# Expert tiles written out, pads stored by two queues, unread products in the passage, one operation per search step

**Profile.** One profiled execution on the slowest core, in us unless ns is written; L12 is line 12 of the kernel. 1 busy time (PEld: TensorE's weight loads), 2 busy tenths in 40 slices (PEclk: granted clock), 3 DMA queues, 4 the chain that ended last, 5 costly groups with the idle time before them and its releaser, 6 DMA issues.

```text
span 948.2 us, 18285 instructions
## 1 busy us (share of the span) xinstructions
PE 750.4 (79%) x5366; PEld 460.2 (49%) x5367; DVE 585.9 (62%) x2086; ACT 444.6 (47%) x1091; POOL 364.9 (38%) x461
## 2 busy tenths in 40 slices
PE   3679999999999999861599999636767677787783
PEld 1234454545454545331599999613434223455462
DVE  6677787878787887446333333235564488878721
ACT  2016665656575666740466666413554301343431
POOL 6003333626363544654000000167775301245474
PEclk8559999999999999995799999856887888889897
DMA  3651434343444332013122222213324411111120
GB/s 98 126 119 50 92 73 89 99 84 104 81 103 84 90 88 62 19 43 95 54 64 66 65 62 66 72 56 95 105 68 133 170 56 45 52 60 54 43 67 28
DMA packets 77532, 73.05 MB, mean 77 GB/s; under 512 B 15556, under 2 KB 65480, under 8 KB 77288
## 3 DMA queue, kind: packets, MB, share of 16 engines
q1 hardware_dynamic: 65294, 55.73, 22.8%
q0 software_dynamic: 6656, 14.69, 5.1%
q10 hardware_dynamic: 5514, 1.79, 1.3%
HBM read 47.40 MB, written 24.77 MB: 76 GB/s over the span
## 4 chain that ended last, share of the span: by engine, by line
PE 51%; DVE 26%; POOL 8%; issue 6%; ACT 4%; DMA 4%; SPq 1%; ACTq 0%; POOLq 0%; DVEq 0%
PE bank L709 8%; PE bank L875 7%; PE bank L884 7%; PE bank L658 7%; DVE M L1703 4%; PE bank L682 4%; DVE arena L2068 4%; POOL arena L1531 4%; PE bank L1035 3%; PE bank L659 2%; DVE M L1704 2%; DVE M L1701 1%; DMA arena<-k_dram 1%; PE bank L718 1%; DVE M L1707 1%
## 5 line engine op out<-in xcount | busy, mean ns | idle before, releaser
L1186 ACT ACTIVATE arena<-bank 128x512 f32<-128x512 f32 x320 | 188.1, 599 | 126.0 <-PE bank L682 123.6
L658 PE MATMUL bank<-arena 96*128 96x384 bf16 (+3 forms) x512 | 145.0, 323 | 41.2 <-DMA arena<-k_dram 16.4
L1480 POOL TENSOR_SCALAR_AFFINE_SELECT arena<-arena 128x512 f32<-128x512 f32 (+1 forms) x160 | 83.5, 543 | 192.5 <-ACT arena L1186 192.1
L1531 POOL DMA_INDIRECT arena<-ys_dram,yrow x64 | 61.5, 961 | 177.0 <-DMA ys_dram<-arena 159.4
L1701 DVE TENSOR_REDUCE M<-bank 128x1 f32<-128x512 f32 x128 | 87.5, 688 | 61.6 <-PE bank L659 60.2
L682 PE MATMUL bank<-arena 128*128 128x384 bf16 (+3 forms) x512 | 122.3, 301 | 3.8 <-ACT arena L1186 3.4
L658 PEld LDWEIGHTS bank<-arena 96*128 96x128 bf16 x512 | 52.0, 101 | 129.2 <-issue 43.4
L1244 ACT ACTIVATE arena<-bank,arena 128x128 f32<-128x128 f32 x288 | 82.1, 367 | 48.5 <-PE bank L875 48.4
L659 PE MATMUL bank<-mask_a,identb 128*128 128x128 bf16 x512 | 102.8, 232 | 0.0
L709 PE MATMUL bank<-arena,Vaug 128*32 128x512 f32 (+3 forms) x1024 | 94.9, 444 | 0.0
L875 PE MATMUL bank<-arena 128*128 128x128 f32 x576 | 80.1, 283 | 0.1
(11 more groups left out here) (274 smaller groups left out, 1341.9 us busy)
## 6 DMA issues: line engine op xcount, KB each, us to landing
arena<-q_dram SPq DMA_DIRECT2D x96, 64.0 KB
arena<-k_dram SPq DMA_DIRECT2D x84, 64.0 KB
arena<-xs_dram SPq DMA_DIRECT2D x72, 64.0 KB, 1.7
ys_dram<-arena SPq DMA_DIRECT2D x72, 64.0 KB, 1.6
xn_dram<-arena SPq DMA_DIRECT2D x8, 512.0 KB, 3.4
q_dram<-arena SPq DMA_DIRECT2D x24, 128.0 KB, 1.7
k_dram<-arena SPq DMA_DIRECT2D x24, 128.0 KB, 1.8
arena<-key_dram SPq DMA_DIRECT2D x12, 256.0 KB, 3.6
```

What stands on the lines that cost most here:

```text
L658: mm(bk[:, cols:cols + w], QP[buf][0:MROW, h, t * P:(t + 1) * P], KP[buf][0:MROW, h, 0:w], start=True, stop=False)
L1186: A(PR[:, q % 2, k, :], bank[2 + u % 2][:], ACT.Exp, scale=SCALE).then_inc(exps_ready, 1)
L1480: last = g.affine_select(out=x, in_=x, compare_op=ALU.is_ge, fill=0.0, base=0, pattern=[[0, int(x.shape[1])], [1, P]], channel_multiplier=-1)
L1531: g.indirect_dma_start(Y[b % 3][i][:, t, :], None, ys_dram, bass.IndirectOffsetOnAxis(ap=yrow[:, b * T + t, i:i + 1], axis=0)).then_inc(ro ...
```

**Old kernel.**

| what | before |
|---|---|
| median of 3 runs | 953.7 us (949.77 to 954.64) |
| profiled execution, its own time | 950.01 us |
| span in its profile | 948.2 us |
| TensorE busy (matmul) | 750.4 us, 79% |
| VectorE busy | 585.9 us, 62% |
| ScalarE busy | 444.6 us, 47% |
| GpSimd busy | 364.9 us, 38% |
| mean granted TensorE clock | 0.887 of full speed |

**Computes.**

```python
x = norm(x + attention(x))                    # 16 heads of 8, causal
logits = x @ Wg                               # 8 experts, the 2 best per token
y = sum over the 2: gate * (gelu(x @ W1[e] + b1[e]) @ W2[e] + b2[e])   # 128 -> 512 -> 128
x = norm(x + y)
x = norm(x + low_rank_mixer(x))               # running sums over the tokens
# balanced assignment: expert e takes the 512 best of the tokens still free
for e in range(8):
    idx_e = top_k(where(taken, -inf, norm(x) @ centroid[e]), 512); taken[idx_e] = True
x = norm(x + routed expert network(x))
```

**Change tried.**

- The expert tiles are no longer loops of four tiles: all 72 are written out on every engine, and the row buffers `XS` are four.
- The pads are stored as soon as the last ranks are known, ahead of the table, four by SyncE's queue and four by ScalarE's. ScalarE's queue also takes the constants of the later stages, and ScalarE does one gelu on a dummy column in the passage.
- `rsqrt(8)` on GpSimd goes ahead of the last two scatters of sequence 6. The last head products of sequence 7 go to another bank and no longer wait for sequence 6's ranks.
- TensorE does 8, 16 and 20 products of 512 columns in the passage that nobody reads. VectorE copies the first four tiles' weights ahead of computing the rows that are gathered later.
- A search round's two operations that form the next threshold become one: the sums have a 17th column that is always reached, and the steps, with the old threshold's part in column 17, are multiplied by the comparison and summed.

```diff
-        XS = [at("XS", [D]) for i in range(2)]
+        XS = [at("XS", [D]) for i in range(4)]
...
+        def store_pads(eng, experts):
+            eng.wait_ge(pads_wanted, 1)
+            eng.wait_ge(small_cleared, 1)
+            for e in experts:
+                row = eng.value_load(padi[0:1, e:e + 1], min_val=0, max_val=E * STRIDE - P)
+                eng.dma_start(xs_dram[bass.ds(row, P), :], zeros[:]).then_inc(pads_stored, 16)
...
+            store_pads(sp, range(E // 2))
             sp.wait_ge(table_ready, 1)
-            for e in range(E):
-                row = sp.value_load(padi[0:1, e:e + 1], min_val=0, max_val=E * STRIDE - P)
-                sp.dma_start(xs_dram[bass.ds(row, P), :], zeros[:]).then_inc(pads_stored, 16)
             for buf in range(2):
                 sp.wait_ge(rows_scattered[buf], 16 * NT)
             sp.wait_ge(pads_stored, 16 * E)
...
-            with sp.Fori(0, TILES // 2 - 3) as i:
...
+            for j in range(4):
+                load_slots(j)
+            for j in range(TILES):
+                if j + 4 < TILES:
+                    load_slots(j + 4)
+                store_slots(j)
...
-            tokens_first(7, 3, bA)
+            tokens_first(7, 3, bank[0])
...
+            keep_clock(bank[1], 8)
+            x1_transpose(7, 1)
+            gate_logits(7)
             ranks(7)
+            keep_clock(bank[1], 16)
             pe.wait_ge(mixer_weights, 1)
             pe.wait_ge(table_ready, 1)
             pe.wait_ge(slots_ready, B)
+            keep_clock(bank[1], 20)
...
-            with pe.Fori(0, TILES // 4 - 1) as i:
...
+            for j in range(TILES):
+                if j + 2 < TILES:
+                    slot_transpose(j + 2)
+                if j + 1 < TILES:
+                    up(j + 1)
+                down(j)
...
+            A(junk[:, 4:5], half[:, 0:1], ACT.Gelu_apprx_tanh)
+            store_pads(act, range(E // 2, E))
...
-            scatter(6, 0)
+            scatter(6, 0, (0, 1, 2))
             rsqrt(8)
+            scatter(6, 0, (3,))
             scatter(7, 1)
...
-                    mm(count_bank(n)[:, 0:WAYS], acc[:, 0:1].to_broadcast([P, P]), way[:], start=True, stop=True).then_inc(totals_ready, 1)
+                    mm(count_bank(n)[:, 0:WAYS + 1], acc[:, 0:1].to_broadcast([P, P]), way[:], start=True, stop=True).then_inc(totals_ready, 1)
...
                     if n:
-                        mark(v.tensor_tensor(ahead, thr, kdelta[:, d:d + 1], ALU.add))
+                        mark(v.tensor_tensor(steps[:, row, WAYS:WAYS + 1], thr, kdelta[:, d:d + 1], ALU.add))
+                    moved = state["n"]
                     meanwhile(n)
                     dve.wait_ge(totals_ready, rounds[0])
-                    link(v.tensor_scalar(reached, count_bank(n + rounds[1])[:, 0:WAYS], want, 0.0, ALU.is_ge, ALU.add, accum_out=nsel))
-                    link(v.scalar_tensor_tensor(thr if n + 1 < len(digits) else result, nsel, size,
-                                                ahead if n else kstep[:, 1, d + 1:d + 2], ALU.mult, ALU.add))
+                    dve.wait_ge(dve_step, moved)
+                    link(v.scalar_tensor_tensor(reached, count_bank(n + rounds[1])[:, 0:WAYS + 1], want, steps[:, row, :], ALU.is_ge, ALU.mult,
+                                                accum_out=thr if n + 1 < len(digits) else result))
```

More of the change, by code:

```diff
@@ L74, in sequence_stack_kernel @@
         ebase = sb("ebase", [P, E])
-        kstep = sb("kstep", [P, 2, len(DIGITS)])
+        kstep = sb("kstep", [P, len(DIGITS)])
         kdelta = sb("kdelta", [P, len(DIGITS)])
-        way = sb("way", [P, WAYS], bf16)
+        way = sb("way", [P, WAYS + 1], bf16)
         lane = sb("lane", [P, 1])
@@ L220, in sequence_stack_kernel @@
         later_col = at("later_col", [NT], bf16)
+        steps = at("steps", [len(DIGITS) + 1, WAYS + 1])
         col_step = at("col_step", [2], bf16)
@@ L243, in sequence_stack_kernel @@
         scratch = at("scratch", [S], bf16)
-        ahead = at("ahead", [1])
         thr = at("thr", [1])
         acc = at("acc", [2], bf16)
-        nsel = at("nsel", [1])
         th = at("th", [2])
@@ L250, in sequence_stack_kernel @@
         above = at("above", [1])
-        reached = at("reached", [WAYS])
+        reached = at("reached", [WAYS + 1])
         below = at("below", [WAYS])
@@ L336, in sequence_stack_kernel @@
         table_ready = sem("table_ready")
+        pads_wanted = sem("pads_wanted")
         pads_stored = sem("pads_stored")
@@ L417, in sequence_stack_kernel @@
         x1_loaded = [sem(f"x1_loaded{buf}") for buf in range(2)]
-        slots_loaded = [sem(f"slots_loaded{buf}") for buf in range(2)]
+        slots_loaded = [sem(f"slots_loaded{buf}") for buf in range(4)]
         slots_stored = [sem(f"slots_stored{buf}") for buf in range(2)]
@@ L550, in _ @@
             sp.dma_start(x1_dram[7, :, :, :], Xb[1][:]).then_inc(x1_saved[1], 16)
[L553 to L557, removed]
+            store_pads(sp, range(E // 2))
             sp.wait_ge(table_ready, 1)
-            sp.wait_ge(small_cleared, 1)
-            for e in range(E):
-                row = sp.value_load(padi[0:1, e:e + 1], min_val=0, max_val=E * STRIDE - P)
-                sp.dma_start(xs_dram[bass.ds(row, P), :], zeros[:]).then_inc(pads_stored, 16)
             for buf in range(2):
@@ L566, in _, with load_slots, store_slots @@
             sp.wait_ge(pads_stored, 16 * E)
[L568 to L574, removed]
-                sp.wait_ge(tile_out_ready, j + 1)
[L576 to L584, removed]
-            with sp.Fori(0, TILES // 2 - 3) as i:
[L586 to L591, removed]
+            def load_slots(j):
+                if j >= 4:
+                    sp.wait_ge(slots_turned, j - 3)
+                row = sp.value_load(tableb[0:1, 0, j:j + 1], min_val=0, max_val=E * STRIDE - P)
+                sp.dma_start(XS[j % 4], xs_dram[bass.ds(row, P), :]).then_inc(slots_loaded[j % 4], 16)
+            def store_slots(j):
+                sp.wait_ge(tile_out_ready, j + 1)
+                sp.dma_start(ys_dram[j * P:(j + 1) * P, :], YS[j % 2]).then_inc(slots_stored[j % 2], 16)
+            for j in range(4):
[4 more added lines that the diff above has]
+                store_slots(j)
             for buf in range(2):
@@ L639, in _, with keep_clock @@
             mm, tr = nc.tensor.matmul, nc.tensor.transpose
+            def keep_clock(bk, n):
+                for i in range(n):
+                    mm(bk[:], onesb[:], identb[:].rearrange("p (o d) -> p o d", o=1).to_broadcast([P, T, D]), start=True, stop=True)
             def project_qk(n, buf):
@@ L844, in _ @@
                 pv(7, 1, 3, part)
+            tokens_first(7, 3, bank[0])
             pe.wait_ge(slots_ready, 7)
-            tokens_first(7, 3, bA)
             att_transpose(7)
             out_project(7)
-            x1_transpose(7, 1)
-            gate_logits(7)
             pe.wait_ge(ucat_ready, 1)
@@ L860, in _, with slot_transpose, up, down @@
             pe.wait_ge(slots_ready, B)
-            def slot_transpose(j, buf, first=False):
-                pe.wait_ge(slots_loaded[buf], 8 * (j - buf) + 16)
-                if not first:
+            keep_clock(bank[1], 20)
+            def slot_transpose(j):
+                pe.wait_ge(slots_loaded[j % 4], 16 * (j // 4 + 1))
+                if j >= 2:
                     pe.wait_ge(slots_copied, j - 1)
-                tr(bank[6 + buf][:, 0:P], XS[buf], identf[:]).then_inc(slots_turned, 1)
-            def up(j, buf, ring, first=False):
+                tr(bank[6 + j % 2][:, 0:P], XS[j % 4], identf[:]).then_inc(slots_turned, 1)
+            def up(j):
                 pe.wait_ge(slots_copied, j + 1)
                 pe.wait_ge(own_ready, j + 1)
-                if not first:
+                if j >= 2:
                     pe.wait_ge(gelu_ready, j - 1)
                 for f in range(FC):
-                    last = mm(bank[buf][:, f * P:(f + 1) * P], own[ring][:, f * P:(f + 1) * P], XST[buf], start=True, stop=True)
+                    last = mm(bank[j % 2][:, f * P:(f + 1) * P], own[j % 4][:, f * P:(f + 1) * P], XST[j % 2], start=True, stop=True)
                 last.then_inc(hidden_ready, 1)
-            def down(j, buf, first=False):
-                e = pe.value_load(tableb[0:1, 1, bass.ds(j, 1)], min_val=0, max_val=E - 1)
+            def down(j):
+                e = pe.value_load(tableb[0:1, 1, j:j + 1], min_val=0, max_val=E - 1)
                 pe.wait_ge(gelu_ready, j + 1)
-                if not first:
+                if j >= 2:
                     pe.wait_ge(tile_out_ready, j - 1)
                 for f in range(FC):
-                    last = mm(bank[2 + buf][:, 0:D], HT[buf][:, f * P:(f + 1) * P], w2[:, bass.ds(e, 1), f, :].rearrange("p o d -> p (o d)"),
+                    last = mm(bank[2 + j % 2][:, 0:D], HT[j % 2][:, f * P:(f + 1) * P], w2[:, bass.ds(e, 1), f, :].rearrange("p o d -> p (o d)"),
```

(112 more changed lines are left out.)

**After the run.** Run time went down by 1.4%.

The changed kernel takes 940.57 us (median of 4 runs, 935.24 to 943.40) against 951.74 us before: a ratio of 0.9864, with a 95% interval of 0.9832 to 0.9895. That is 11 us less, where 27 were forecast. Measured again beside the experiments it took 932.96 us against 953.22, a ratio of 0.9754 (0.9705 to 0.9803).

What follows compares the result with a forecast made beforehand. The prediction took the passage as bounded by pads, then the last scatter, the expert tiles by TensorE, and most search rounds by VectorE's chain. It summed 9 + 8 + 10 = 27 us, 953.7 to 927 us, range 916 to 941.

Steps and rivals of the forecast that it cites:

- The passage: Stage before the expert tiles: with pads stored earlier, the last scatter ends the wait; 9 us with the first tiles' gain.
- The first tiles: Start of the expert tiles: unread products and the early gelu should save 1 to 2 us, within the passage's 9.
- The tiles: Expert tiles, bounded by TensorE: written out, 72 tiles gain up to 0.15 us each, counted as 8 of 10.8 us.
- The search: Search rounds, mostly bounded by VectorE's chain: 57 of 77 rounds become 0.17 us shorter each, 10 us.
- The rival: Expert tiles: written-out code fetched anew makes tiles take 2.5 us, losing 33 us, to 968 us; chance of slower 0.06.

**Why the prediction held in part.**

The kernel became faster by 11 us, and by 20 in a second measurement (ratios 0.9864, interval 0.9832 to 0.9895, and 0.9754, interval 0.9705 to 0.9803); 27 were forecast. The gain has two sources: the expert tiles started 7.3 us earlier in the span, and the search took 7.9 us less. Of the 16 us that are missing in the first measurement, the largest part, 7.4, was lost in the expert tiles to a new wait, and 5.2 behind the search. Written out, a tile takes TensorE 1.90 us where the loops averaged 2.04. But at 12 of the 72 tiles TensorE stood waiting for rows: a packet of the written-out code was fetched in the time of their load, which then took 2.4 to 3.0 us instead of 1.7, and each load goes out only 2.2 us before its rows are wanted. With loads issued one tile earlier, and nothing else changed, these waits were gone; the tile stage fell from 148.1 to 140.8 us, and the kernel took 925.8.

- **The passage, forecast 9 us, measured 7.3.** That the pads ended the wait, and that behind them the last scatter would end it, was right. That it landed at 449.9 us, where 450 was forecast, is partly luck: it started 3.8 us earlier and not 2.5, and took 4.0 us to land where the forecast allowed 2.8. The 460.9 us that the prediction took for the landing of the first tile's rows were the second's; the first transpose stood at 459.9. With the pads stored late again the way from the last scatter to the first transpose was 10.5 us, against 6.6 with the change and 10.2 before, so 3 to 4 us are the pads'. Putting the last rsqrt ahead of two scatters gave its 2.5: it started at 426.7, after six scatters, and at 429.8 before, after eight; 0.5 of the 3.0 between lay ahead of these scatters. The Trainium skill, in "DMA: Bandwidth & Descriptors", section "Issuing engines are not separate DMA queues", says that issuing from several engines at once saves only the time that the sequencer needs to issue. The trace agrees: eight pads from one queue were issued over 8.1 us (441.9 to 450.0), four and four from two queues over 4.1 (437.6 to 441.7).
- **The first tiles, forecast 1 to 2 us of these 9 by unread products and an early gelu in the passage: missed.** The last twenty unread products ran from 443.1 to 447.5 us, and then TensorE waited 5.1 us for the rows. The granted clock was 0.50 from 454 to 458 us, and eight matmuls of an up product took 1.71 us, not 0.89. So the clock was low again when the tiles began. The products of sequence 7's last rows, behind the first eight unread ones, did run faster: 0.67 and 1.42 us against 1.13 and 1.89.
- **The tiles, forecast 8 us, measured 0.6: the step that failed.** Its half on TensorE was right. The prediction read the pairs of slow tiles as the cost of the loops, and written-out tiles do run at 1.90 us; with loads earlier the stage is 7.9 us shorter than before the change. What failed is the premise that TensorE alone would bound the written-out tiles. That the row buffers do not end a wait was true of the kernel before, and the sum took it over to the kernel after. The 12 tiles that waited took 2.17 to 2.69 us instead of 1.90, 6.1 us in sum. In the tile stage 12 packets of 16 KB ran on the queue that fetches instructions, against 2 with the loops, and the load that met one took 2.4 to 3.0 us. The lead of a load had always been short: 2.4 us in the median in the loops, where with two buffers a load waited for the transpose of the tile two before it. Four buffers took that wait away, but in the new order of SyncE's queue the load of tile j+5 follows the store of tile j, where the loops had issued it ahead of that store. So the lead became 2.2 us (a load went out at 533.4, for a transpose that would have followed at 535.6), and one that took 2.8 us came too late. With loads one tile earlier the lead is 4.1 us; loads of up to 2.95 us were still there, and TensorE waited for none. The Trainium skill, in "Perfetto Trace Analysis", section "DMA Optimizations", says that it may make sense, above all with loops or control flow, to give inputs to one issuing engine and outputs to another. No run here tried that; that the load hangs behind the store is what this trace shows.
- **The search, forecast 10 us, measured 7.9.** The mechanism was right, 0.20 us per round. Putting the two operations back cost 7.5 us in the search and 9.6 us of the whole on the same chip. The wider operation cost nothing, so the 0.03 us allowed for it were not needed, but fewer rounds gained than the 57 counted. Of the 76 stretches from one count pass to the next, 46 became 0.15 to 0.25 us shorter, 9.2 us in sum; the other 30 became shorter or longer and lost 1.3 us together. What set each of those was not worked out.
- **Behind the search, not in the sum: 5.2 us lost in the first trace.** The search ended earlier than the rows of a later expert had been gathered. TensorE waited 0.55 us for them and 0.84 for ScalarE, and the clock fell to 1.2 GHz for 13.7 us. In all three traces with both waits it fell right there (for 13.7, 13.7 and 3.4 us). In both traces with unread products in these waits it stayed at 2.4 GHz there, and with the pads stored late, where the first wait was missing, it stayed too. But with the two operations put back it fell without the first wait, and in the medians the unread products brought 1.5 us at most (931.4 against 933.0, with intervals that overlap). So the low clock came with these waits, but whether they cause it, and what sets its length, is not settled.
- **The rival, that written-out code is fetched anew for every tile and tiles take 2.5 us, to 968 us, came true in a small part only.** No trace shows TensorE stopped by the fetching of its own code: tiles ran at 1.90 us in a row once their rows were there. But about every sixth row load was lengthened by the fetching, which no term of the sum held. That the packets lengthen the loads is read from their meeting: in all seven traces of written-out tiles no load from the seventh on without such a packet took over 2.10 us, and the one long load of the loops (2.65 us) had one too. No run took the fetching away and left the order of the loads.

The two measurements of the changed kernel differ by 7.6 us in the median, but their profiled executions, 938.63 and 937.13 us, by 1.5 only. Between these two the stage behind the search was 3.0 us shorter in the second and the tiles 2.2, while the first transpose and the stage ahead of the search came to 1.8 us more each. What made the median of the second lower still stays open. The prediction also put the constants that were moved to ScalarE's queue at nothing. They may have delayed the last scatter: it took 3.96 us to land, and from 443 to 447 us, while they were issued, the DMA engines were busy 0.95 of the time. With the pads stored late these constants were all issued 4 us ahead of the last scatter, and it landed after 2.5 us. No run held the constants back alone.

**What to carry to other kernels.**

When the engine at the limit is made faster, count again how long before its use each load is issued: take the place of the load in its queue, behind which wait it stands, and compare that lead with the longest landing time, not with the median. More buffers give no lead if the queue's order holds the load back. Code written out is fetched while it runs, so look in the profile's DMA queues for instruction packets beside the loads that took long. And what becomes faster may overtake a transfer that had always been on time; look at the first wait behind the stage, and at the clock after it.

**What the runs showed of the hardware that was not expected.**

The loads of tile rows, 64 KB each, took 1.7 us in the median in the loops and 1.8 written out, but in the written-out stage about every sixth took 2.4 to 3.0 us, some 12 us after the one before (533.4, 545.5, 557.7, 569.9). In the time of each of these a packet of 16 KB was fetched on the instruction queue, and no load from the seventh on without such a packet took over 1.95 us. With loads one tile earlier loads of this length remained, and no tile behind the first two waited for one. And the same kernel, with the same waits in the same places, had a low clock of 13.7 us in one execution and of 3.4 us in another, which moved a stage of 54 us by 3 us.
